# Small convolution matrices as the moving operand, with the fourth quarter's chain and its values moved

**Profiler page.** One profiled execution on the slowest core, in us unless ns is written; L12 is line 12 of the kernel. 1 busy time (PEld: TensorE's weight loads), 2 busy tenths in 40 slices (PEclk: granted clock), 3 DMA queues, 4 the chain that ended last, 5 costly groups with the idle time before them and its releaser, 6 DMA issues. The chain is left out here.

```text
span 2724.6 us, 54364 instructions
## 1 busy us (share of the span) xinstructions
PE 2451.8 (90%) x16364; PEld 2083.0 (76%) x16364; DVE 1819.7 (67%) x3927; ACT 1237.6 (45%) x1810; POOL 1380.5 (51%) x1227
## 2 busy tenths in 40 slices
PE   3778997889978999999999999999995999999945
PEld 0224533867756999999999999999995899999944
DVE  4887067956665667766767667766763688888843
ACT  3652286567752333333333333333331666666622
POOL 1673155656752455445544554445533466666720
PEclk9886598989997999999999999999997999999965
DMA  8442578012226000000000000000001455555458
GB/s 193 123 120 67 120 214 269 5 47 69 77 69 238 10 18 18 18 11 16 18 18 13 13 18 18 16 9 14 14 12 38 145 165 166 166 169 169 139 200 293
DMA packets 93269, 239.43 MB, mean 88 GB/s; under 512 B 20953, under 2 KB 35677, under 8 KB 92512
## 3 DMA queue, kind: packets, MB, share of 16 engines
q1 hardware_dynamic: 65120, 172.87, 21.6%
q10 hardware_dynamic: 10752, 33.04, 3.8%
q0 software_dynamic: 17280, 32.32, 3.3%
HBM read 142.69 MB, written 94.93 MB: 87 GB/s over the span
## 5 line engine op out<-in xcount | busy, mean ns | idle before, releaser
L903 ACT ACTIVATE pt<-ps 128x512 f32<-128x512 f32 x512 | 299.7, 597 | 485.8 <-PE ps L982 471.5
L1230 PE MATMUL ps<-va,pt 128*128 128x129 f32 x4096 | 498.0, 274 | 0.0
L2068 POOL DMA_INDIRECT slots_x<-xg,sslot x248 | 246.0, 992 | 484.0 <-DVE sslot L1810 362.3
L1230 PEld LDWEIGHTS ps<-va,pt 128*128 128x128 f32 x4096 | 480.7, 191 | 3.5
L2094 POOL DMA_INDIRECT y_tok<-ye,ids x284 | 287.4, 1012 | 183.8 <-DVE ye L1889 77.2
L1746 DVE TENSOR_REDUCE nmax<-ps 128x1 f32<-128x1024 f32 x256 | 305.7, 1214 | 14.5 <-PE ps L1241 11.8
L980 PE MATMUL ps<-qt,xt 128*128 128x256 f32 x1024 | 295.9, 289 | 1.5 <-DVE qt L1818 1.4
L982 PE MATMUL ps<-qt,xt 128*128 128x256 f32 x1024 | 288.6, 282 | 0.0
L981 PE MATMUL ps<-qt,xt 128*128 128x256 f32 x1024 | 288.5, 282 | 0.0
L954 ACT ACTIVATE hm<-ps,wr 128x512 f32<-128x512 f32 x284 | 193.6, 690 | 167.7 <-PE ps L982 167.3
L1341 PE MATMUL ps<-w_sb,hm 128*128 128x128 f32 x2272 | 265.1, 275 | 0.0
(11 more groups left out here) (351 smaller groups left out, 5421.5 us busy)
## 6 DMA issues: line engine op xcount, KB each, us to landing
wr<-in_w_rows SPq DMA_DIRECT2D x71, 578.0 KB, 3.8
slots_x<-blank SPq DMA_DIRECT2D x108, 216.0 KB, 3.1
xe<-slots_x SPq DMA_DIRECT2D x71, 288.0 KB
xin<-in_x SPq DMA_DIRECT2D x32, 512.0 KB, 3.3
y_tok<-zeros SPq DMA_DIRECT2D x64, 256.0 KB, 2.1
hm<-y_tok SPq DMA_DIRECT2D x32, 512.0 KB, 4.9
out<-ot ACTq DMA_DIRECT2D x32, 512.0 KB, 5.0
xc<-in_x SPq DMA_DIRECT2D x32, 256.0 KB, 8.4
```

The costliest lines, as they stand in the source:

```text
L903: nc.scalar.activation(pt[:, qq % 2, 2 * kp:2 * kp + 2, :], ps[:, 4 + kp % 2, :].rearrange("p (k n) -> p k n", k=2), ACT.Exp).then_inc(exp ...
L1230: ins = mm(ps[:, 6 + q % 2, 0:C + 1], pt[:, q // 2 % 2, k, q % 2 * P:(q % 2 + 1) * P], va[:, k, :], start=(k == 0), stop=(k == TILES - 1))
L2068: g.indirect_dma_start(slots_x, bass.IndirectOffsetOnAxis(sslot[:, k:k + 1], 0), rows_of(b)[:, k, :], None, bounds_check=SLOTS - 1, oob_is ...
```

**Old kernel.**

| what | value |
|---|---|
| median of 3 executions | 2720.59 us (2718.76 to 2723.23) |
| the profiled execution: time, span | 2726.38 us, 2724.6 us |
| mean granted TensorE clock | 0.933 |
| busy share of the span | PE 90%, DVE 67%, POOL 51%, ACT 45% |
| image loop, first matmul of turn 1 (L1024) | 234.79 us |
| first matmul of turn 9, after the last 121x121 matrix | 333.64 us |
| start of the last convolution of the loop (L1029) | 439.22 us |
| first transpose of the stage of products (L1124) | 452.96 us |
| result of the products read (L1645) | 560.13 us |

**Task.**

```python
x1, x2, x3, x4 = jnp.split(x, 4, axis=1)
xa1 = x1 * jax.nn.sigmoid(conv(jax.nn.relu(bn(conv(x1, pa_w1))), pa_w2))
xa2 = jax.nn.relu(bn(conv(x2, la_w, padding=(1, 1))))
xm = blurpool(maxpool3(x3))                         # 11x11 per channel
xh1 = conv(xm, mra_h1, padding=ph, groups=DS)       # and xw1, xh2, xw2: four depthwise convolutions
gate = jax.nn.sigmoid(bn(xh1 + xw1 + xh2 + xw2))
xa3 = x3 * gate[:, :, ri][:, :, :, ci]
x4p, idx1 = maxpool2x2(x4)
xg = ga12(x4p, ...)                                 # pooled again to 8x8: depthwise 5x5, 7x7, a gate, 1x1
xa4 = maxunpool2x2(bn(xg), idx1)
x_att = jnp.concatenate([xa1, xa2, xa3, xa4], axis=1)
return x + conv(jax.nn.relu(bn(conv(x_att, mlp_w1))), mlp_w2)
```

**Modification.** For each channel, a matmul had the 121x121 matrix as the stationary operand and 32 columns of inputs as the moving one. Now the 121x32 inputs are stationary and the matrix moves through as 121 columns. The result lies by image on partitions and by position in the row, so the transposes of the output are gone; the statistics per channel come from sums over the row and a matmul with `mean32`, the scales are 8 columns wide, and the gates go to their place by way of DRAM. The transposes of the input stand ahead of the loop. The fourth quarter's chain takes the turns 5 to 15 in place of 9 to 22, and its masks follow it. On SyncE a clear of 36 transfers moves behind the loads of the gates. In the stage of products ScalarE copies each image's pooled values to PSUM, and VectorE reads them there; both loads are waited for ahead of the first image.

```diff
+    d["mean32"] = blocks(np.full((DS, DS), 1.0 / (DS * XM * XM), np.float32))
...
-        out_t = p3[0:XM * XM, 1, 0:BG * P].rearrange("p (b q) -> p b q", b=BG)
+        mean32 = p3[:, 1, 0:P]
+        xmt = scratch[0:XM * XM, :]
...
+        def value4(p):
+
+            return ps[3 * DS:4 * DS, 6 + p, 0:HP * HP]
...
+                if n == 1:
+                    sp.wait_ge(mra_full, 1)
+                    sp.dma_start(mean32, d["mean32"]).then_inc(w_ld, 16)
...
-            clear(rows // 9, rows // 9)
             for n in range(2, 4):
                 sp.wait_ge(mask_ready, n + 1)
                 store_masks(n)
-            sp.wait_ge(gate_ready, 1)
+            sp.wait_ge(part_ld, X3_IN)
+            sp.wait_ge(gate_ready, BG)
+            sp.dma_start(gates_d.rearrange("j n c s -> (j n) (c s)"), mr[:, :]).then_inc(part_ld, 16)
             sp.wait_ge(mask_st, 64 * 4)
-            sp.wait_ge(part_ld, X3_IN)
-            for g in range(G):
-                sp.dma_start(gate3[:, g * BG * XM * XM:(g + 1) * BG * XM * XM], mr[DS * g:DS * (g + 1), :]).then_inc(part_ld, 16)
+            sp.wait_ge(part_ld, GATES_OUT)
+            for j in range(G):
+                sp.dma_start(gate3[BG * j:BG * (j + 1), :].rearrange("c (n s) -> c n s", s=XM * XM),
+                             gates_d[j, :, :, :].rearrange("n c s -> c n s")).then_inc(part_ld, 16)
+            clear(rows // 9, rows // 9)
...
+                elif b == ROOTS_AT:
+                    root(2, n=BG, at=6)
+                    root(3)
+                elif b == ROOTS_AT + 2:
 
                     act.wait_ge(mr_scale, 1)
-                    nc.scalar.activation(mr[:, :], mr[:, :], ACT.Sigmoid, bias=mr_sc[:, 1:2], scale=mr_sc[:, 0:1]).then_inc(gate_ready, 1)
-                elif b == 24:
-                    root(3)
+                    for c in range(BG):
+                        part = slice(c * XM * XM, (c + 1) * XM * XM)
+                        nc.scalar.activation(mr[:, part], mr[:, part], ACT.Sigmoid,
+                                             bias=mr_sc[:, 1, c:c + 1], scale=mr_sc[:, 0, c:c + 1]).then_inc(gate_ready, 1)
...
-                     gate3[:, bass.ds(b * XM * XM, XM * XM)].rearrange("p (a o) -> p a o", o=1).broadcast_to([DS, XM * XM, 3])).then_inc(wide3_ready, 1)
+                     gate3[:, bass.ds(b * XM * XM, XM * XM)].rearrange("p (a o) -> p a o", o=1).broadcast_to([DS, XM * XM, 3]))
+                copy(value4(p), v4[3 * DS:4 * DS, bass.ds(b * HP * HP, HP * HP)]).then_inc(wide3_ready, 1)
...
-            act.wait_ge(part_ld, GATE3_IN)
+            act.wait_ge(part_ld, V4_IN)
             for b in range(2):
                 widen(b, b)
-            act.wait_ge(part_ld, V4_IN)
             with act.Fori(0, B // 2 - 1) as i:
                 for p in range(2):
                     tile_copies(i, p)
                     widen(i * 2 + p + 2, p)
             for p in range(2):
                 tile_copies(B // 2 - 1, p)
+            act.wait_ge(mlp_ld, 16)
+            copy(mlp1p[:, 0, :], mlp1[:, :]).then_inc(mlp_hi, 1)
             act.wait_ge(mlp_ld, 32)
...
+            pe.wait_ge(xm_ready, 1)
+            pe.wait_ge(la_evac, 4 + B)
+            for b in range(BG):
+                ins = nc.tensor.transpose(ps[0:XM * XM, 6 + b // 4, b % 4 * P:(b % 4 + 1) * P],
+                                          xm[:, :].rearrange("p (s b) -> p b s", b=BG)[:, b, :], ident)
+            ins.then_inc(mra_full, 1)
+
 
             for n in range(WARM):
                 mm(bank(2)[:, 0:3 * P], ident, consts[:, 0:3 * P], start=True, stop=True)
+            pe.wait_ge(mra_ready, 1)
...
-                    o = ps[0:XM * XM, 6 + ch // 16, ch % 16 * 32:ch % 16 * 32 + 32].rearrange("p (b g) -> p b g", g=G)
+                    o = ps[DS * (ch // BG):DS * (ch // BG + 1), 6 + n % 2, c * XM * XM:(c + 1) * XM * XM]
                     for k in range(4):
                         at = (k * MRA_CH + c) * XM * XM
-                        ins = mm(o, taps[:, n % 2, at:at + XM * XM], xmt.rearrange("p b (g c) -> p b g c", g=G)[:, :, :, ch],
+                        ins = mm(o, xmt.rearrange("p (n c) -> p n c", c=DS)[:, :, ch], taps[:, n % 2, at:at + XM * XM],
                                  start=(k == 0), stop=(k == 3))
                 ins.then_inc(taps_free, 1)
-
-            pe.wait_ge(xm_ready, 1)
-            pe.wait_ge(la_scale, 1)
-            for b in range(BG):
-                ins = nc.tensor.transpose(ps[0:XM * XM, 4 + b // 4, b % 4 * P:(b % 4 + 1) * P],
-                                          xm[:, :].rearrange("p (s b) -> p b s", b=BG)[:, b, :], ident)
-            ins.then_inc(mra_full, 1)
...
                 if b <= DS // MRA_CH:
-                    if b == 1:
-                        pe.wait_ge(mra_ready, XM_TURNED)
                     mra_channels(b - 1)
-                elif b == 9:
+                if b == 5:
                     pe.wait_ge(a_ready, 1)
                     mm(bank(4), gm[:, P:2 * P], a1[:, :], start=True, stop=False)
                     mm(bank(4), gm[:, 2 * P:3 * P], a2[:, :], start=False, stop=True).then_inc(comb_full, 1)
-                elif b == 10:
-                    pe.wait_ge(mra_ready, MRA_DONE)
+                elif b == 6:
                     pe.wait_ge(comb_ready, 1)
                     for q in range(BG):
-                        ins = nc.tensor.transpose(ps[:, 4 + q // 4, q % 4 * P:q % 4 * P + XM * XM], out_t[:, q, :], ident[0:XM * XM, 0:XM * XM])
-                    ins.then_inc(mra_full, 1)
-                elif b == 11:
-                    pe.wait_ge(mra_ready, MRA_TURNED)
-                    for q in range(BG):
-                        ins = mm(ps[0:64, 5 + q // 4, (q % 4) * P:(q % 4 + 1) * P], comb[:, :].rearrange("p (s b) -> p b s", b=BG)[:, q, :], ident,
+                        ins = mm(ps[0:64, 4 + q // 4, (q % 4) * P:(q % 4 + 1) * P], comb[:, :].rearrange("p (s b) -> p b s", b=BG)[:, q, :], ident,
                                  start=True, stop=True)
                     ins.then_inc(combT_full, 1)
-                elif b == 12:
-                    pe.wait_ge(own_moments, OF_MR)
-                    mm(ps[:, 7, 0:2], mean4, st[:, 2, 0:2], start=True, stop=True).then_inc(all_moments, 1)
-                elif b == 13:
+                elif b == 7:
                     pe.wait_ge(agg_ready, 1)
                     mm(ps[:, 4, 0:32], sqm[:, :], agg[:, :], start=True, stop=True).then_inc(sq_full, 1)
-                elif b == 16:
+                elif b == 9:
                     pe.wait_ge(sigw_ready, 1)
                     for q in range(BG):
-                        ins = mm(bank(4).rearrange("p (s b) -> p b s", b=BG)[:, q, :], sigw[:, q * P:(q + 1) * P], ident2, start=True, stop=True)
+                        ins = mm(bank(5).rearrange("p (s b) -> p b s", b=BG)[:, q, :], sigw[:, q * P:(q + 1) * P], ident2, start=True, stop=True)
                     ins.then_inc(sigb_full, 1)
-                elif b == 18:
+                elif b == 10:
                     pe.wait_ge(gated_ready, 1)
                     mm(bank(5), gm[:, 3 * P:4 * P], a1[:, :], start=True, stop=True).then_inc(cw_full, 1)
-                elif b == 19:
+                elif b == 12:
+                    pe.wait_ge(w_ld, W_ALL + 16)
+                    pe.wait_ge(own_moments, OF_MR)
+                    mm(ps[:, 4, 0:2 * BG], mean32, st8[:, 0:2, :].rearrange("p k c -> p (k c)"), start=True, stop=True).then_inc(all_moments, 1)
+                elif b == 13:
                     pe.wait_ge(attn_ready, 1)
-                    mm(bank(6), gm[:, 4 * P:5 * P], a2[:, :], start=True, stop=True).then_inc(p2_full, 1)
-                elif b == 22:
+                    mm(bank(5), gm[:, 4 * P:5 * P], a2[:, :], start=True, stop=True).then_inc(p2_full, 1)
+                elif b == 15:
                     pe.wait_ge(own_moments, OF_Z)
-                    mm(ps[:, 7, 0:2], mean4, st[:, 1, 0:2], start=True, stop=True).then_inc(all_moments, 1)
+                    mm(ps[:, 5, 0:2], mean4, st[:, 1, 0:2], start=True, stop=True).then_inc(all_moments, 1)
...
-            v.tensor_copy(xmt.rearrange("p b q -> p (b q)"), ps[0:XM * XM, 4:6, :].rearrange("p k n -> p (k n)")).then_inc(mra_ready, 1)
+            v.tensor_copy(xmt.rearrange("p (g b c) -> p b g c", g=G, c=DS), ps[0:XM * XM, 6:8, :].rearrange("p k (q g c) -> p (k q) g c", q=4, g=G)).then_inc(mra_ready, 1)
...
+            dve.wait_ge(taps_free, DS // MRA_CH)
+            link(v.tensor_copy(mr[:, :].rearrange("p (k n) -> p k n", k=2), ps[:, 6:8, 0:BG // 2 * XM * XM]))
             dve.wait_ge(sigb_full, 1)
-            tt(a1[:, :], comb[:, :], bank(4), ALU.mult).then_inc(gated_ready, 1)
-            mask(1)
+            tt(a1[:, :], comb[:, :], bank(5), ALU.mult).then_inc(gated_ready, 1)
+            per_channel = lambda t: t.rearrange("p (c s) -> p c s", c=BG)
+            square = scratch[:, 0:BG * XM * XM]
```

(101 more changed lines are left out.)

**Predicted.** TensorE was taken to bound the image loop and, after the change, the products. From 2720.6 us, 45 us for the products' earlier start and 12 us for PSUM gave 2664; plus 4 for new waits, 2668 us, range 2650 to 2702.

**Outcome.** Faster: a run takes 1.2% less time than it did.

The changed kernel takes 2691.70 us (median of 4, 2683.65 to 2695.66) beside 2721.91 us of the kernel before: ratio 0.9883, 95% interval 0.9855 to 0.9912, so 30 us less. 2668 us was predicted, in a range of 2650 to 2702 us.

The account below looks back on a forecast made before the run.

Parts of the forecast that it names:

- the swap is no gain by itself: Image loop, 121x121 matmuls: swapped operands take 4.0 us per image at the high clock, against 3.74 us for the old form.
- the gain is the clock: Image loop, first eight images: TensorE's granted clock, 0.50 before, was expected to rise because the engine streams nearly all the time.
- a likeness with the products: Image loop: TensorE would stream nearly all the time, as in the products, where the clock was held.
- The first eight turns were forecast to get 35 us shorter: Image loop: eight images at 7.9 us each, some 64 us with small extras, against 98.9 us.
- A turn was priced at 7.9 us: Image loop, each of the first eight images: 1.98 + 1.90 + 4.0 us on TensorE.
- The products were forecast to start near 408 us: Start of the products stage: 408 us instead of 452.96, 45 us earlier, despite a 28.48 us clear on SyncE's queue.
- The 4 us set aside for new waits: Whole kernel: 4 us added to the summed 2664 us for new waits.
- The PSUM operand was forecast to be worth 12 us: Products: VectorE's two multiplications fall from 2.56 to about 1.3 us, leaving TensorE as bound; 32 x 0.4 = 12 us.
- its own two paces: Products: VectorE's 3.26 us per image before, TensorE's 2.7 us per image after.
- The fourth quarter's chain ahead of the loop's end: End of the image loop: the chain finishes before it, so the pooled values need no longer wait after it.
- The way to the other side: Strongest slower case: clock stays 0.50, weight loads +20 us, products' start unchanged, PSUM operand brings 12 us; 2729 us, slower 0.04.

**Why the prediction was right in its direction and too large in its size.**

- **Main cause.** With 121x121 matrices stationary and 32 columns moving, TensorE's granted clock was 0.50 (the 1.2 GHz level) in most of the first eight turns of the image loop: 0.59 from 236 to 285 us, 0.50 from 285 to 330 us. With the matrices moving through as 121 columns it is 1.00 (2.4 GHz). Swapping only the operands in the kernel before took it from 2722.98 to 2677.35 us (45.6 us less); swapping them back in the changed kernel took that from 2693.22 to 2737.77 us (44.6 us more). The two agree. The whole change brought only 30 us (2721.91 to 2691.70 us), because its other parts together cost some 18 us.
- **The forecast held that the swap is no gain by itself and that the gain is the clock: right.** At clock 1.00 a turn's 32 matrix instructions take 3.58 us in the old form and 3.47 in the new; 4.0 us had been estimated for the new one. That the clock would rise had been argued from a likeness with the products, where the engine streams nearly all the time; why the old form loses the clock no run shows. The Trainium skill, "TensorE: Matmul & The Clock Gate", section "What's actually happening", says the clock gate follows how busy the engine has been recently. The traces agree only in part: the engine's busy column is full at both levels (27.00 of 27 us at 0.50, 25.00 of 25 us at 1.00), and what differs is what it did.
- **The first eight turns were forecast to get 35 us shorter: too small.** In the second profile of the changed kernel, which took 2693.72 us and so lies near the median, the eight turns take 52.8 us (234.28 to 287.09 us) instead of 98.9, 46 us less. A turn was priced at 7.9 us and took 6.6. The last convolution of the loop starts at 385.93 us instead of 439.22, 53.3 us earlier.
- **The products were forecast to start near 408 us: this step failed.** They start at 431.31 us in the second profile (420.85 in the first one), so of 53 us gained in the loop only 22 arrive. The forecast named the right obstacle, a clear of 36 transfers (blank rows that only a later layer needs) on SyncE's queue ahead of the pooled values, and its length (28.5 us, measured 27.70), but did not work out when it begins. In both profiles the products start 39.2 us after the clear does, so a start at 408 us needs the clear to begin by 369 us. The last masks' stores hold the queue until 384.75 us, the gates then go out to DRAM and come back, and the clear begins only at 392.06 us. With the clear moved behind the values the products start at 405.98 us and the kernel takes 2670.34 us: the clear ahead of the values costs 22.9 us by the medians, and 14.5 us between two profiles in which the clock dipped alike. The 4 us set aside for new waits were far too few.
- **The PSUM operand was forecast to be worth 12 us: mechanism right, size off.** Two multiplications by the pooled values fall from 2.56 to 1.30 us an image, as foreseen. But the pace was then to be TensorE's 2.7 us an image. It became 3.13 us, from 3.31 before (the forecast read 3.26; its own two paces would have made 18 us, and it took 12). The order of events shows a ring over two images, of transposes, ScalarE's copies and VectorE, in which the new copy (0.38 us) is a link, while VectorE's third operation grew from 0.52 to about 0.95 us. The stage is 5 to 6 us shorter than before (102.2 and 101.3 against 107.2 us), and 8.4 us shorter than in the changed kernel with the values back in SBUF, which took 2703.30 us in all, 10.1 us more. The Trainium skill, "SBUF — State Buffer", section "SBUF: two separate sides", says that a VectorE operation with two SBUF inputs and a GpSimd operation that reads SBUF lock each other out of a shared port pair. The traces agree: beside GpSimd 690 ns each with one operand in PSUM and 1320 ns with both in SBUF, and 1.29 us for two with both in SBUF while GpSimd was idle.
- **The fourth quarter's chain ahead of the loop's end, so that the values need not wait: no gain seen.** The swap alone, with that chain in its old turns, is faster than the whole change (ratio to the kernel before 0.9832 against 0.9897, some 18 us), and without the swap the rest of the change is 17.9 us slower than the kernel before (2737.77 against 2719.86 us). In that rest, as measured with the swap in place, the clear's place costs 22.9 us and the PSUM operand brings 10.1; the remaining 5 us were not taken apart. The earlier turns were never tried by themselves.
- **The way to the other side** was priced at 2729 us: a clock that stays low, 20 us for weight loads of 32 columns, the products at their old start, 12 us back from PSUM. Putting the old operands back gave 2737.77 us, near that sum but by another way: those weight loads do not occur in it, and the products start at 478.97 us, 26 us later than before, because the clear begins only at 439.65 us. That the two numbers lie close is luck.
- **So the total, 2668 us forecast and 2691.70 measured,** lies inside the stated range with errors on both sides: the loop gained more than forecast, the wait ahead of the products took back more, and the products gained about half.

**What to carry to other kernels.**

Read the granted clock of each stage beside its busy share: a stage that is 100% busy at half clock loses time in all its matmuls. Here the choice of the stationary operand decided it, though both forms take the same time at full clock. After such a gain look for the next wait before the next stage; here it was a queue of transfers nobody needed yet, 28 us long, ahead of 3 us of transfers that everybody waited for. And split a change: one of its parts brought 45 us, the rest took 18 us back.

**What the runs showed of the hardware.**

- With the operands swapped back, the low clock often fell on other work than the 32-column matmuls. The third turn's 32 matrix instructions ran at a granted clock of 0.99 (259.0 to 262.5 us, 3.58 us long), and the hidden layer and convolution right behind them at 0.51 (262.5 to 269.5 us), although they move 512 columns each; after these the clock was back at 0.92 for the next matrix instructions (269.6 to 273.3 us). TensorE was busy throughout. Looking only at the instructions that run slowly would have blamed the wrong ones.
- The 32-column form did not hold the clock low all the time. With the operands swapped back it was 0.70 from 236 to 285 us and 0.53 from 285 to 330 us, and the matrix instructions of the last of the eight turns ran near the high clock again in both profiles (3.79 and 3.85 us). Why it comes back there was not tried.
- In two profiles of the same changed kernel, the one with the lower TensorE clock was the faster one (2683.65 against 2693.72 us). In the first the clock was 0.59 from 350 to 370 us; GpSimd, fed by that loop, was busy 11.66 of the 30 us from 340 to 370 us, and VectorE's third and fourth masks took 7.5 us each. In the second the clock was 0.97 from 350 to 370 us, GpSimd was busy 17.30 of those 30 us, and the masks took 12.1 and 11.7 us (single operations 0.69 us without, 2.7 us behind a GpSimd operation). The masks lie on the chain to the products, the loop does not: products from 420.85 us in the first, from 431.31 in the second. The link is argued from these times and no run tested it. With the values back in SBUF the clock dipped too (0.66 from 340 to 370 us), the masks took 7.5 and 11.6 us and the products started between the two, at 426.18 us.
